# Attention stage of an adaLN transformer block with written-out call orders, and more of the weight splitting on VectorE

## What was changed

Between the QK products and the whole-tile part of the MLP, each engine's loops are replaced by a list of single calls, in a new order that is not the same as the old one. The V products and output products are cut into parts so that other calls can stand between them. The low halves of V's tiles 8 to 11 and of MLP tiles 2 to 4 (18 to 20) go from GpSimd to VectorE; two more modulation tiles go from VectorE to GpSimd and ScalarE. A copy of the silu row is put into PSUM, and eight of VectorE's modulation calls read it from there. The output bias is split into high and low rows, so its products are fp32r and not fp32. The low half of the second layernorm's first four parts goes from GpSimd to VectorE in two pieces, and its high half on ScalarE is written straight from PSUM. The gate and second-norm modulation tiles interleave in the stream. The second block's transposes use banks 6 and 7 as before; the first block's now use 4 and 5.

```diff
+N_PAIRED = 2
...
-STREAM += [("mod", (GA, k)) for k in range(DK)]
-BEFORE_O = 8
-STREAM += NORM2[:BEFORE_O]
+for _k in range(DK):
+    STREAM += [("mod", (GA, _k)), NORM2[_k]]
 STREAM += [("w", O0 + n) for n in range(N_O)]
-STREAM += NORM2[BEFORE_O:]
+STREAM += NORM2[DK:]
 for _n in range(N_MLP):
     STREAM.append(("w", MLP0 + _n))
     if _n >= 13 and (_n - 13) % 3 == 0 and (_n - 13) // 3 < DK:
         STREAM.append(("mod", (GB, (_n - 13) // 3)))
 MOD_ORDER = [_n for _kind, _n in STREAM if _kind == "mod"]
 
-POOL_MODS = [(GA, _k) for _k in range(DK)] + [NORM2[n][1] for n in (11, 14)]
...
+POOL_MODS = [(GA, _k) for _k in range(DK)] + [NORM2[n][1] for n in (9, 11, 13, 15)]
...
+PSUM_MODS = range(2 * DK, 2 * DK + 8)
+S_BANK = 4
...
+LO_BY_POOL = [12, 13, 14, 15, 16, 17]
+LO_BY_VECTOR = list(range(N_QK)) + [8, 9, 10, 11, 18, 19, 20] + list(range(MLP0 + EARLY_MLP, MLP0 + N_MLP))
...
-            for n in range(V0, O0):
-                weight_lo(n)
             pool.wait_ge(s_ready, 1)
             multiply_mod(0)
             multiply_mod(1)
-            tail_diagonal(0)
             multiply_mod(2)
             multiply_mod(3)
-            tail_diagonal(1)
             multiply_mod(4)
             multiply_mod(5)
+            tail_diagonal(0)
             multiply_mod(6)
             multiply_mod(7)
+            weight_lo(12)
+            weight_lo(13)
+            weight_lo(14)
+            tail_diagonal(1)
             tail_diagonal(2)
-            weight_lo(O0)
             tail_diagonal(3)
+            weight_lo(15)
             join_values(0)
-            weight_lo(O0 + 1)
             join_values(1)
-            weight_lo(O0 + 2)
             join_values(2)
             join_values(3)
-            weight_lo(O0 + 3)
             multiply_mod(8)
+            multiply_mod(9)
+            multiply_mod(10)
+            multiply_mod(11)
             join_values(4)
-            multiply_mod(9)
-            for u in range(5, N_UNITS - 1):
-                join_values(u)
-            for n in range(MLP0, MLP0 + 2):
-                weight_lo(n)
-            join_values(N_UNITS - 1)
-            def mlp_input_lo(s):
-                pool.wait_ge(h2_hi, s + 1)
-                c = slice(0, DK // 2)
-                G.tensor_tensor(h2[:, c, s, 1, :], h2_tmp[:, c, :], h2[:, c, s, 0, :].bitcast(F32), ALU.subtract
-                                ).then_inc(h2_lower, 1)
-
-            weight_lo(MLP0 + 2)
-            mlp_input_lo(0)
-            weight_lo(MLP0 + 3)
-            weight_lo(MLP0 + EARLY_MLP - 1)
-            mlp_input_lo(1)
+            join_values(5)
+            join_values(6)
+            weight_lo(16)
+            join_values(7)
+            join_values(8)
+            join_values(9)
+            join_values(10)
+            join_values(11)
+            weight_lo(17)
...
+            def silu_to_psum():
+
+                act.wait_ge(k_lo, PAIRS)
+                COPY(ps[:, S_BANK:S_BANK + 2, :].rearrange("p b c -> p (b c)"), s_row[:]).then_inc(s_copied, 1)
+
+            def tail_sum():
+                act.wait_ge(vsum_full, 1)
+                COPY(vsum, ps[:, 7, :]).then_inc(vsum_ready, 1)
+
+            def output_bias_hi():
+                act.wait_ge(bo_loaded, 16)
+                act.wait_ge(w_used, O0)
+                COPY(bias_row(0), bo_row.rearrange("p (k t) -> p k t", k=DK)).then_inc(bo_hi, 1)
...
+            def mlp_input_hi(s, k):
+
+                if k % 4 == 0:
+                    act.wait_ge(h2_full, 2 * s + k // 4 + 1)
+                if k == 0:
+                    act.wait_ge(mod2_ready, 1)
+                    if s:
+                        act.wait_ge(h2_lower, N_PAIRED)
+                A(h2_tmp[:, k, :], ps[:, t_bank(s) + k // 4, P * (k % 4):P * (k % 4) + P], ACT.Identity,
+                  bias=mod_c[:, SB, k:k + 1], scale=mod_c[:, CB, k:k + 1])
+                A(h2[:, k, s, 0, :], ps[:, t_bank(s) + k // 4, P * (k % 4):P * (k % 4) + P], ACT.Identity,
+                  bias=mod_c[:, SB, k:k + 1], scale=mod_c[:, CB, k:k + 1]).then_inc(h2_hi, 1)
...
+            weight_hi(8)
+            weight_hi(9)
+            weight_hi(10)
+            weight_hi(11)
+            key_hi(0)
+            sum_mod(0)
+            key_hi(1)
+            key_hi(2)
+            key_hi(3)
+            query_hi(0)
+            query_hi(1)
+            query_hi(2)
+            query_hi(3)
             value_hi(0)
+            sum_mod(1)
+            silu_to_psum()
             exponents(0)
+            sum_mod(2)
+            exponents(1)
+            exponents(2)
             value_hi(1)
-            for u in range(N_UNITS):
-                probs_hi(u)
-                if u + 1 < N_UNITS:
-                    exponents(u + 1)
-                for n in range(ACT_STEPS[u]):
-                    sum_mod(sum(ACT_STEPS[:u]) + n)
-                if u < 2:
-                    value_hi(u + 2)
-                if u == 2:
-                    act.wait_ge(vsum_full, 1)
-                    COPY(vsum, ps[:, 4, :]).then_inc(vsum_ready, 1)
-                if 3 <= u < 3 + N_O:
-                    weight_hi(O0 + u - 3)
-                if u >= 4:
-                    normalise_values(u - 4)
-                if u == 7:
-                    for half in range(2):
-                        gate_row_evac(ga_row, half, half, GA_BANKS[half])
-                if u == 8:
-                    transposed_values_hi(0)
-            for n in range(MLP0, MLP0 + 3):
-                weight_hi(n)
-            for u in range(N_UNITS - 4, N_UNITS):
-                normalise_values(u)
-                if u == N_UNITS - 2:
-                    transposed_values_hi(1)
+            probs_hi(0)
+            sum_mod(3)
+            sum_mod(4)
+            sum_mod(5)
+            sum_mod(6)
+            exponents(3)
+            weight_hi(12)
+            weight_hi(13)
+            probs_hi(1)
+            value_hi(2)
+            value_hi(3)
+            exponents(4)
+            weight_hi(14)
+            probs_hi(2)
...
+            normalise_values(8)
+            weight_hi(17)
+            normalise_values(9)
+            weight_hi(18)
+            probs_hi(10)
+            probs_hi(11)
+            transposed_values_hi(1)
+            mlp_input_hi(0, 0)
+            mlp_input_hi(0, 1)
+            mlp_input_hi(0, 2)
+            mlp_input_hi(0, 3)
+            normalise_values(10)
+            normalise_values(11)
             transposed_values_hi(2)
-            for n in range(MLP0 + 3, MLP0 + EARLY_MLP):
-                weight_hi(n)
-
-            for s in range(OWN):
-                act.wait_ge(h2_full, 2 * s + 1)
-                act.wait_ge(mod2_ready, 1)
-                if s:
-                    act.wait_ge(h2_lower, s)
-                for k in range(DK // 2):
-                    A(h2_tmp[:, k, :], ps[:, t_bank(s), P * k:P * k + P], ACT.Identity, bias=mod_c[:, SB, k:k + 1],
-                      scale=mod_c[:, CB, k:k + 1])
-                act.drain()
-                COPY(h2[:, 0:DK // 2, s, 0, :], h2_tmp[:, 0:DK // 2, :]).then_inc(h2_hi, 1)
-
+            weight_hi(19)
+            weight_hi(20)
+            mlp_input_hi(1, 0)
...
+                s = s_row[:]
+                if n in PSUM_MODS:
+                    if n == PSUM_MODS[0]:
+                        dve.wait_ge(s_copied, 1)
+                    s = ps[:, S_BANK:S_BANK + 2, :].rearrange("p b c -> p (b c)")
+                V.scalar_tensor_tensor(out=t, in0=t, scalar=1.0, in1=s, op0=ALU.mult, op1=ALU.mult,
...
+            def output_bias_lo():
+                dve.wait_ge(bo_hi, 1)
+                V.tensor_tensor(bias_row(1), bo_row.rearrange("p (k t) -> p k t", k=DK), bias_row(0).bitcast(F32),
+                                ALU.subtract).then_inc(bo_lo, 1)
...
+            def mlp_input_lo(s, k):
+
+                dve.wait_ge(h2_hi, 2 * N_PAIRED * s + k + 2)
+                c = slice(k, k + 2)
+                V.tensor_tensor(h2[:, c, s, 1, :], h2_tmp[:, c, :], h2[:, c, s, 0, :].bitcast(F32), ALU.subtract
+                                ).then_inc(h2_lower, 1)
...
+            weight_lo(8)
+            weight_lo(9)
+            weight_lo(10)
+            weight_lo(11)
+            key_lo(0)
+            key_lo(1)
+            key_lo(2)
+            key_lo(3)
+            query_lo(0)
+            query_lo(1)
+            query_lo(2)
+            query_lo(3)
+            masks()
+            row_max(0)
+            value_lo(0)
+            modulate(16)
+            modulate(17)
+            modulate(18)
+            row_max(1)
+            row_max(2)
+            modulate(19)
+            modulate(20)
+            modulate(21)
+            value_lo(1)
+            row_max(3)
+            probs_lo(0)
+            row_max(4)
+            modulate(22)
+            row_max(5)
+            denominators(0)
...
+            residual(0, 0)
+            residual(0, 1)
             normalise(0)
-            for n in (1, 2):
-                transposed_values_lo(n)
```

(314 more changed lines are left out.)

90 lines of the change are left out of this document (39 added, 51 removed).

## What the kernel has to compute

```python
mod = (_silu(L0_c) @ L0_wmod).reshape(L0_c.shape[0], 6, 1, -1)
sa, ca, ga, sb, cb, gb = (mod[:, 0], mod[:, 1], mod[:, 2], mod[:, 3], mod[:, 4], mod[:, 5])
ga = (2 * (ga >= 0) - 1) * jnp.maximum(jnp.abs(ga), 0.25)   # gb likewise
h = _layernorm(x, axis=-1) * (1 + ca) + sa
x = x + ga * _L0_attn_ref(h, ...)   # 8 heads of 64, causal, softmax over the keys; b = 4, s = 512, hidden 1024
h = _layernorm(x, axis=-1) * (1 + cb) + sb
x = x + gb * _L0_ffn_ref(h, ...)    # silu(h Wg^T) * (h Wu^T), times Wd^T; d_ff = 2752
```

## Baseline

| what | value |
|---|---|
| time, median of 3 | 380.41 us (380.19 to 381.34) |
| the profiled execution | 379.33 us, slowest core's span 377.5 us |
| PE / DVE / ACT / POOL busy | 331.0 / 257.2 / 171.4 / 75.6 us |
| DMA | 71.36 MB, 189 GB/s mean |

### One profiled run, no edit

The page is one execution under the profiler, slowest core; times in us unless marked ns, Lnnn a source line. Parts: engine busy times, 40 slices in busy tenths (PEclk is TensorE's granted clock), DMA queues, the critical chain, the costliest instruction groups (busy, mean ns, idle before and its releaser), DMA issues.

```text
span 377.5 us, 4661 instructions; the slowest of 8 cores (375.0 to 377.5 us)
## 1 busy us (share of the span) xinstructions
PE 331.0 (88%) x1660; PEld 273.4 (72%) x1660; DVE 257.2 (68%) x424; ACT 171.4 (45%) x310; POOL 75.6 (20%) x53
## 2 busy tenths in 40 slices
PE   3159999998797779779679999999999999999993
PEld 1148887786576447648578888888888888888882
DVE  3888885659698923836658777777765666666525
ACT  2254556477662404432157455544454545554420
POOL 0000009894392801455110000000000000000002
PEclk9999999999556558659869999999999999999999
DMA  7999999634987653050308778978886466620002
GB/s 211 325 329 285 338 303 346 231 113 128 291 258 269 225 166 111 1 161 7 112 2 246 241 245 245 271 256 250 251 236 199 156 184 182 203 70 0 3 0 112
DMA packets 20331, 71.36 MB, mean 189 GB/s; under 512 B 2642, under 2 KB 2642, under 8 KB 20308
## 3 DMA queue, kind: packets, MB, share of 16 engines
q1 hardware_dynamic: 20308, 71.07, 60.0%
HBM read 70.01 MB, written 1.05 MB: 188 GB/s over the span
## 4 chain that ended last, share of the span: by engine, by line
PE 66%; DVE 15%; ACT 5%; issue 4%; DMA 3%; DVEq 3%; POOL 3%; SPq 0%; ACTq 0%
PE ps L1055 19%; PE ps L834 10%; PE ps L1056 10%; PE ps L835 9%; PE ps L836 9%; DVE raw L599 6%; DMA x_other<-x_in 2%; POOL aw_l L304 2%; PE ps L1068 2%; PE ps L952 1%; DVEq L647 1%; PE ps L963 1%; DMA raw<-w_o 1%; ACT ht_h L423 1%; DVE ht_l L654 1%
## 5 line engine op out<-in xcount | busy, mean ns | idle before, releaser
L1055 PE MATMUL ps<-h,mlp_w 128*128 128x512 f32 x312 | 110.9, 398 | 0.0
L1056 PE MATMUL ps<-h,mlp_w 128*128 128x256 f32 x312 | 87.6, 281 | 0.0
L605 DVE TENSOR_TENSOR mlp_w<-raw,mlp_w 128x1024 fp32r<-128x1024 f32 x60 | 73.4, 1223 | 15.1 <-ACT mlp_w L397 15.0
L1055 PEld LDWEIGHTS ps<-h,mlp_w 128*128 128x128 f32 x312 | 58.6, 188 | 14.3
L397 ACT CAST mlp_w<-raw 128x1024 fp32r<-128x1024 f32 x65 | 67.6, 1046 | 0.0
L1056 PEld LDWEIGHTS ps<-h,mlp_w 128*128 128x128 f32 x312 | 58.9, 189 | 0.7
L599 DVE SCALAR_TENSOR_TENSOR raw<-raw,s_row 128x1024 f32<-128x1024 f32 x38 | 52.7, 1413 | 0.0
L375 POOL TENSOR_TENSOR y_sb<-y_sb,x_own 128x512 f32<-128x512 f32 x2 | 2.6, 1278 | 180.3 <-DVE y_sb L824 180.3
L834 PE MATMUL ps<-mlp_w,a_h 128*128 128x512 f32 x84 | 33.1, 394 | 0.0
L835 PE MATMUL ps<-mlp_w,a_h 128*128 128x512 f32 x84 | 32.9, 392 | 0.0
L836 PE MATMUL ps<-mlp_w,a_l 128*128 128x512 f32 x84 | 32.7, 389 | 0.0
(11 more groups left out here) (148 smaller groups left out, 636.1 us busy)
## 6 DMA issues: line engine op xcount, KB each, us to landing
raw<-w_mlp SPq DMA_DIRECT2D x65, 512.0 KB, 5.1
raw<-w_mod SPq DMA_DIRECT2D x48, 512.0 KB, 9.4
raw<-w_qk SPq DMA_DIRECT2D x8, 512.0 KB, 12.6
raw<-w_v SPq DMA_DIRECT2D x4, 512.0 KB, 13.0
raw<-w_o SPq DMA_DIRECT2D x4, 512.0 KB, 6.4
x_other<-x_in SPq DMA_DIRECT2D x2, 512.0 KB, 5.9
x_own<-x_in SPq DMA_DIRECT2D x2, 512.0 KB, 6.3
y_out<-y_sb SPq DMA_DIRECT2D x4, 256.0 KB, 2.5
```

The costliest lines, as they stand in the source:

```text
L605: V.tensor_tensor(lo, slot(("w", n)), hi.bitcast(F32), ALU.subtract).then_inc(lo_dve, 1)
L1055: mm(ps[:, bank, :], wh[:, c], h2[:, k].rearrange("p s a t -> p (s a t)"), start=k == 0, stop=False)
L1056: last = mm(pair_half(ps[:, bank, :], 0), wl[:, c], h2[:, k, :, 0, :], start=False, stop=k == DK - 1)
```

## Timing with the edit

The edit saved 7.5% of the run time.

The changed kernel takes 352.25 us (median of 4, 349.89 to 353.44) against 380.55 us before: a ratio of 0.9246, 95% interval 0.9195 to 0.9297, so 28.3 us faster by the medians and 28.7 us by the ratio. A second measurement on another occasion gave 0.9242 (0.9195 to 0.9288). The profiled execution took 352.56 us, with a slowest core's span of 350.7 us.

The account below looks back on a forecast made before the run. The prediction took TensorE's in-order waits for other engines, between the V products and the first MLP tiles, as the time to win. Its terms, -8 - 3.5 - 3 + 4 = -10.5 us, gave 370 us, range 361 to 379.

Parts of the forecast that it names:

- The stretch: The change acts between about 60 and 210 us; TensorE is busy for all of 210 to 340 us, so an earlier MLP start comes through.
- Gaps, -8 us: From 95 to 191 us TensorE stands idle for 21.4 us in in-order waits; the new order recovers about 8 us.
- The granted clock, no term: TensorE's clocks of 0.55, 0.67 and 0.84 from 95 to 191 us were quoted, but no gain was priced for them.
- fp32r bias, -3.5 us: The output bias's eight matmuls cost 7.1 us; as fp32r they should cost about half, 3.5 us less.
- Modulation calls beside GpSimd, -3 us: VectorE's call takes 1.22 us alone, 3.38 beside GpSimd; eight PSUM reads and fewer GpSimd splits save 3 us.
- Seven low halves on VectorE, +4 us: Seven halves moved from GpSimd add 8.5 us to VectorE, mostly outside its busy 95 to 140 us; 4 us charged.
- The way to a slower kernel: VectorE's fixed list, with 8.5 us more work, makes TensorE wait: 385.4 us; slower by over 0.3% had chance 0.12.

## Review

### Why the change gave more than double the gain that was forecast

The main cause: the new order of calls takes away much of TensorE's waiting in the attention stage, and with it more than half of the time lost to the low clock that it ran at there. Between 60 us and the first down product of the MLP, on the slowest core, the time lost to the lower clock fell from 27.5 to 13.1 us, 14.4 us of a gain of 26.1 us there; idle time gave 9.8 us and less work 1.9 us. The whole kernel went from 380.6 to 352.3 us. Two runs stand behind this. With the old order left as it was and its waits filled with 119 useless matmuls, the granted clock over a core's span rose from 0.90 to 0.92 up to 0.96 to 0.97 and the kernel took 372.9 us, 8.9 us less, though it did 23 us more matmul work. And with the order changed and three other parts taken back (the silu row in PSUM, the split bias, and MLP tiles 2 to 4 on VectorE), the kernel took 361.2 us: 19.3 us of the 28.8 us were there, and the loss to the clock, over eight cores, fell from 24.7 to 13.0 us.

The 14.4 us are the clock's share of the account, and not what it would bring by itself, because a faster TensorE waits longer for the other engines. By itself it brought at least 8.9 us, as the filled waits show.

Point by point, what the prediction said:

- **The stretch.** It said that what brings the MLP forward comes through to the end, since TensorE is busy throughout 210 to 340 us. Right: 26.3 us were won before the first product of the MLP's down projection, and the spans differ by 26.8 us.
- **Gaps, -8 us.** Nearly right in size: 9.8 us of idle time went with the whole change, and 5.5 us of it with the three other parts taken back (before, changed and with the parts taken back: 23.2, 13.4 and 17.7 us on the slowest cores; 24.3, 13.8 and 17.3 us over all eight). Of the waits that the traces list from 60 to 200 us, those for ScalarE fell from 7.4 to 1.9 us and those for GpSimd from 5.7 to 1.8 us; those for VectorE stayed, 9.9 and 9.7 us.
- **The granted clock, no term.** This is the step that failed. The prediction quoted clocks of 0.55, 0.67 and 0.84 and then priced only the idle time, as if each matmul would go on at the rate that it had. The two rates stand in the timeline before as start-to-start steps of products of the same size, 0.23 us in the V products and 0.43 us in the output projection:

```profile
88.06 0.39 PE L835 MATMUL ps<-aw_l,ht_h 128*128 128x512 f32 x1
88.29 0.39 PE L836 MATMUL ps<-aw_h,ht_l 128*128 128x512 f32 x1
...
135.89 0.63 PE L836 MATMUL ps<-aw_h,vt_l 128*128 128x512 f32 x1
136.32 0.63 PE L834 MATMUL ps<-aw_h,vt_h 128*128 128x512 f32 x1
```

  A closed gap changes the rate of the work around it. How much stood to be won could be worked out from the trace before: TensorE's busy times of 35.1, 26.8 and 12.7 us in the three stretches from 95 to 191 us, at clocks of 0.55, 0.67 and 0.84, hold 0.45 x 35.1 + 0.33 x 26.8 + 0.16 x 12.7 = 26.7 us that are only slowness, more than the 21.4 us of idle time. The missing term measured -14.4 us in the account. With it the sum would have been -10.5 - 14.4 = -24.9 us, 355.5 us; with the 8.9 us that filled waits brought, 361.0 us, and then the waits removed were worth more than the 8 us forecast, which no run separates.
- **fp32r bias, -3.5 us.** Too large, and for the same reason. The matmuls fell from 7.1 to 4.1 us of busy time, but with the fp32 form put back into the changed kernel they are busy for 4.9 us: 0.8 us is the form, and the other 2.2 us came without it, in a stretch that runs more at the full clock. The prediction halved a cost that it had read at the low clock. That kernel took 353.0 and 355.1 us, which isn't told apart from 352.3 us, so on the path the size is open between 0 and 3 us.
- **Modulation calls beside GpSimd, -3 us.** Too small: with the silu row back in SBUF the kernel was 5.0 us slower, and single calls took 3.40 us where the changed kernel has none above 1.22 us. Not every VectorE call is free of GpSimd in the changed kernel: a call of the row maxima on 128 x 2 numbers takes 2.12 us beside a GpSimd multiplication and 0.17 us elsewhere.
- **Seven low halves on VectorE, +4 us.** For the three MLP tiles the sign was wrong or the price nil: with them back on GpSimd the kernel took 355.4 us, 2.2 us more by its ratio, with intervals that overlap. VectorE had room for them: after two of the three it stands idle for 4.22 us (below). And in the kernel before, GpSimd's splits of MLP tiles held VectorE up in the second block's residual, which is on the chain that ends last. The first two lines are VectorE's additions there, the third is GpSimd's splits at that time:

```profile
176.85 2.11 DVE L748 TENSOR_TENSOR x_own<-x_own,h_tmp 128x512 f32<-128x512 f32 x1
...
180.41 1.34 DVE L748 TENSOR_TENSOR x_own<-x_own,h_tmp 128x512 f32<-128x512 f32 x1
```

```profile
175.57 5.62 POOL L304 TENSOR_TENSOR mlp_w<-raw,mlp_w 128x1024 fp32r<-128x1024 f32 x2
```

After the change, with GpSimd idle there, the same addition takes 0.69 us both times:

```profile
153.42 0.69 DVE L814 TENSOR_TENSOR h_tmp<-ps,ga_row 128x512 f32<-128x512 f32 x1 [4.22 <-PE ps L984]
154.20 0.69 DVE L816 TENSOR_TENSOR x_own<-x_own,h_tmp 128x512 f32<-128x512 f32 x1
...
156.34 0.69 DVE L816 TENSOR_TENSOR x_own<-x_own,h_tmp 128x512 f32<-128x512 f32 x1
```

  But taking the tiles off GpSimd is not what did it. With the three tiles back on GpSimd its splits ran from 148.89 to 158.30 us, were over before the residual at 158.85 us, and both additions took 0.69 us as well: the new order moved the two apart.

- For the V tiles the charge has a trace behind it. After the change TensorE ends the V products at about 94.9 us and not 89.2 us. It waits for VectorE on the way, for a V tile's low half and for Q's, and right behind the V products for the low half of V itself (waits in us, times, longest):

```profile
PE ps L1075 <- DVE v_parts L753: 3.0, 1, 3.0
PE ps L982 <- DVE q_l L737: 1.8, 1, 1.8
PE ps L982 <- DVE aw_l L683: 0.6, 1, 0.6
```

  One split of a V tile took 3.48 us while GpSimd multiplied beside it, where three splits just before took 3.50 us together:

```profile
57.67 3.50 DVE L683 TENSOR_TENSOR aw_l<-raw,aw_h 128x1024 fp32r<-128x1024 f32 x3 [0.24 <-ACT aw_h L394]
63.39 3.48 DVE L683 TENSOR_TENSOR aw_l<-raw,aw_h 128x1024 fp32r<-128x1024 f32 x1 [2.22 <-ACT aw_h L394]
```

```profile
60.54 5.24 POOL L314 TENSOR_TENSOR raw<-raw,s_row 128x1024 f32<-128x1024 f32 x2 [59.09 <-DMA raw<-w_mod]
```

  How much of the 5.7 us is due to these tiles and how much to the order, which puts two more attention units' scores before the end of V, wasn't tried. It was paid back many times over: from there to the end of the second block's output products it is 59.0 us instead of 85.8.

The way to a slower kernel that the prediction named, VectorE's list holding TensorE up, did not outweigh the rest: of the waits for VectorE 5.4 us now stand in this early part, but in all they are 9.7 us against 9.9 us before.

What the Trainium skill says on both points agrees with these traces. "TensorE: Matmul & The Clock Gate", section "What's actually happening", says that the clock of the array is let through by how busy TensorE has lately been, with 1.2 GHz as the level without activity and 2.4 GHz as the other; here the same work ran at 0.43 and at 0.23 us a product, and filling the waits raised the granted clock. "SBUF — State Buffer", section "Who interferes with whom", says that a VectorE instruction with two inputs in SBUF contends with a GpSimd instruction that reads SBUF, and calls the shared ports an exclusive lock. The call of 3.40 us agrees, as it ended 1.1 us after GpSimd's own beside it did. By that rule the PSUM operand takes the contention away, and no such call in the changed kernel took over 1.21 us.

What stays open: the split of the order's 19.3 us. It holds not only the order of the calls but also their finer parts, the V tiles' low halves on VectorE, two modulation tiles moved off VectorE, the interleaved stream of tiles and the new way to the second layernorm's halves, and none of these was run by itself. The size of the bias term is open too. The rest of the clock loss, 13.1 us, wasn't followed up; the low stretch from about 103.3 us comes after waits of 2.96 and 1.25 us at 95 to 102 us.

### What to carry to other kernels

When TensorE is shown busy at a granted clock of about a half, price the gaps twice: once for the idle time and once for the slow work around them. Here the second was the larger share of the account, 14.4 against 9.8 us, and brought at least 8.9 us when it was tried by itself. A cost that is read at the low clock, like the bias products' 7.1 us, is partly the clock's and is not to be counted again. Before a call is moved onto an engine that looks loaded, look for what the other engine's call of that moment does to it: an addition of 0.69 us that lasts 2.11 us beside GpSimd says that the move may be free, though where GpSimd's call stands in time can do the same. And filling waits with harmless matmuls in the old order is a cheap test of how much of a stage is clock.

### What was unexpected

Matmuls with an all-zero stationary operand raise the granted clock: 0.903 to 0.921 over a core's span became 0.960 to 0.968, and useful products beside them sped up from 0.43 to 0.23 us. In the kernel before, the clock fell at about 95.6 us after a wait of only 0.98 us, the first of over 0.7 us since at least 60 us, and stayed at the lower level until about 119.7 us, although TensorE was busy for most of that time:

```profile
94.27 0.30 PE L943 MATMUL ps<-v_parts,pt_h 128*128 128x128 f32 x1 [0.98 <-ACT ga_row L495]
...
96.17 0.74 PE L834 MATMUL ps<-k_h,q_h 64*128 64x512 f32 x1
...
103.28 1.12 PE L916 MATMUL ps<-ident,probs 128*128 128x128 f32 x4 [2.78 <-ACT probs L447]
...
120.46 0.50 PE L834 MATMUL ps<-k_h,q_h 64*128 64x512 f32 x1
```

The same product of scores takes 0.74 us in the second line and 0.50 us in the last.
